# Decoder layer on eight cores: last pair with z after the scan, one sum of squares, and two output products as three F32R products

### What is the reference?

```python
# x (64, 64, 256), 48 heads of 64 channels, state 128
xn = _rms(x, norm_w)
z, xc, B, C, dt = jnp.split(xn @ in_proj_w.T, ...)
xc = silu(causal convolution of 4 taps over xc, started from conv_state)
# per head: h = dA * h + B_t (x) x_t ;  y_t = C_t . h + D * x_t
y = _rms(y, inner_norm_w)                       # mean of squares over all 3072 channels
out = (y * silu(z)) @ out_proj_w.T
x1 = _layernorm(x + (x + out))
# attention of each sequence over its 64 context rows, 32 heads of 8
q = rope(x1 @ Wq, pos); k, v = split(ctx @ Wkv); k = rope(k, pos)
x2 = _layernorm(x1 + softmax(q k^T / sqrt(8)) v @ Wout + bout)
gate = silu(x2 @ Wg); up = x2 @ Wu
return _layernorm(x2 + (gate * up) @ Wd)        # hidden 704
```

### Which lines change?

- `PAIRS` is 24, so the last pair is pair 23. In it TensorE does `initial` and `scan` first, then one product for centring the queries' weights, and only then `gate_in`.
- The squares of the last pair are added to `ssq` by GpSimd like all others (ahead of the second `keys`), and TensorE makes one product per tile with `ones` instead of two.
- The output products of pairs 21 and 22 are made as three F32R products. ScalarE rounds the high parts of `wo` and `yz`; GpSimd makes the low part of `wo`, VectorE that of `yz`.
- The two blocks of the queries' weights are added on VectorE, centred by one product, and the result is added in place into `wq`, between `y` and the gate of the last pair; `wqc` goes.
- Three tiles, not two, of the last output product stand ahead of the first residual transposes. The query transposes of tile 0 stand ahead of the residual transposes of tile 1. On GpSimd the order becomes `keys(1)`, `values(0)`, root, `keys(2)`.
- The counters of the layer norms are one semaphore.

The diff, cut to its core:

```diff
 XW_STEP, FW_STEP = 1, 2
+SPLIT_OUT = (PAIRS - 3, PAIRS - 2)
 FULL = HID // P
...
         dmv = sb("dmv", [R_ALL, BATCH, 2, T // 2], F32R)
+        acc_start = end()
         acc = sb("acc", [P, PRE, T])
         xl = sb("xl", [P, KT, T], F32R)
+        wx_raw_start = end()
         wx_raw = sb("wx_raw", [P, X_RAW, D])
...
+        sb, end = region(nc, wx_raw_start)
+        y_first = sb("y_first", [P, 2, T], F32R)
+        sb, end = region(nc, acc_start)
+        y_second = sb("y_second", [P, 2, T], F32R)
...
         v2 = sb("v2", [P, TILES, 2, X_PAIRS, V_COLS])
-        wqc = sb("wqc", [P, KT, D])
         x1_t = sb("x1_t", [P, KT, T])
...
+        wq_sum = k_raw[:, 0]
+        y_parts = ((y_first[:, 0], y_first[:, 1]), (y_second[:, 0], y_second[:, 1]))
...
                     pe.wait_ge(s["ce"], k)
+                if k == PAIRS - 1:
+                    pe.wait_ge(s["zh_lo"], k + 1)
                 c = slice(KT * P, ZH)
...
                     pe.wait_ge(s["v_sb"], 2)
+                if k in SPLIT_OUT:
+                    i = SPLIT_OUT.index(k)
+                    hi, lo = y_parts[i]
+                    pe.wait_ge(s["wx_lo"], PAIRS + i + 1)
+                    pe.wait_ge(s["yz_lo"], i + 1)
+                    for t in ts:
+                        c = slice(t * P, (t + 1) * P)
+                        into = b_o[t // 2][:, t % 2 * D:(t % 2 + 1) * D]
+                        for y_part, w in ((hi, wx[:, i, 0]), (hi, wx[:, i, 1]), (lo, wx[:, i, 0])):
+                            last = pe.matmul(into, y_part[:, c], w, start=False, stop=False, skip_group_check=True)
+                    last.then_inc(s["p_out"], 1)
+                    return
                 for t in ts:
...
                 v_proj(t)
+            def centre_queries():
+                pe.wait_ge(s["xw_in"], 16 * 5)
+                pe.wait_ge(s["wq_sum"], 1)
+                pe.wait_ge(s["k_sb"], CT)
+                pe.matmul(bank[0][:, 0:D], less_mean[:], wq_sum, start=True, stop=True).then_inc(s["p_mean"], 1)
             for k in range(PAIRS):
-                if k:
+                if k == PAIRS - 1:
+                    initial(k)
+                    scan(k)
+                    centre_queries()
                     gate_in(k)
-                    for i in batch_after(k - 1)[3:]:
-                        difference(i)
-                scan(k)
-                if k:
-                    initial(k)
+                else:
+                    if k:
+                        gate_in(k)
+                        for i in batch_after(k - 1)[3:]:
+                            difference(i)
+                    scan(k)
+                    if k:
+                        initial(k)
                 if k + 1 < PAIRS:
...
             pe.wait_ge(s["y"], PAIRS)
-            for i, (src, done, n) in enumerate(((ssq[:], "ssq", PAIRS - 1), (sq[:, (PAIRS - 1) % 2], "sq", PAIRS))):
-                pe.wait_ge(s[done], n)
-                for t in range(TILES):
-                    last = pe.matmul(bank[4][:, t:t + 1], src[:, t * P:(t + 1) * P], ones[:], start=i == 0 and t == 0, stop=i == 1,
-                                     skip_group_check=True)
+            pe.wait_ge(s["ssq"], PAIRS)
+            for t in range(TILES):
+                last = pe.matmul(bank[4][:, t:t + 1], ssq[:, t * P:(t + 1) * P], ones[:], start=True, stop=True)
             last.then_inc(s["p_sum"], 1)
...
-            pe.wait_ge(s["xw_in"], 16 * 5)
-            for kt in range(KT):
-                last = pe.matmul(bank[5][:, 0:D], less_mean[:], wq[:, kt], start=kt == 0, stop=kt == KT - 1)
-            last.then_inc(s["p_sum"], 1)
+            out_proj(PAIRS - 1, range(2, 3))
...
                 pe.wait_ge(s["r1"], t + 1)
-                if t == 1:
-                    pe.wait_ge(s["wqc"], KT)
                 for kt in range(KT):
...
                     last = pe.matmul(bank[4 + t][:, 0:D], x1_t[:, kt, t * P:(t + 1) * P],
-                                     wqc[:, kt], start=kt == 0, stop=kt == KT - 1)
+                                     wq[:, kt], start=kt == 0, stop=kt == KT - 1)
                 last.then_inc(s["p_q"], 1)
...
             r1_to_channels(0)
-            out_proj(PAIRS - 1, range(2, TILES))
+            out_proj(PAIRS - 1, range(3, TILES))
             q_product(0)
...
             v_proj(3)
+            queries(0)
             r1_to_channels(1)
-            queries(0)
             r1_to_channels(2)
...
+            def round_wo(i):
+                k = SPLIT_OUT[i]
+                act.wait_ge(s[f"wo_in{k % O_RAW}"], 16 * (k // O_RAW + 1))
+                act.wait_ge(s["p_x"], PAIRS - X_SPLIT + i + 1)
+                act.activation(wx[:, i, 0], wo_raw[:, k % O_RAW], ACT.Copy).then_inc(s["wx_hi"], 1)
+            def round_y(i):
+                k = SPLIT_OUT[i]
+                act.wait_ge(s["gate"], k + 1)
+                if i == 0:
+                    act.wait_ge(s["wx_lo"], PAIRS)
+                else:
+                    act.wait_ge(s["p_xt"], PAIRS - 2)
+                act.activation(y_parts[i][0], yz[:, k % 2], ACT.Copy).then_inc(s["yz_hi"], 1)
...
                     square(k - 1)
+                if k - 1 in SPLIT_OUT:
+                    round_y(SPLIT_OUT.index(k - 1))
+                if k == PAIRS - 1:
+                    square(k)
                 if k:
...
                         decay(i)
-            square(PAIRS - 1)
+                if k + 1 in SPLIT_OUT:
+                    round_wo(SPLIT_OUT.index(k + 1))
...
+            def rest_y(i):
+                k = SPLIT_OUT[i]
+                dve.wait_ge(s["yz_hi"], i + 1)
+                if i == 1:
+                    dve.wait_ge(s["p_xt"], PAIRS - 1)
+                dve.tensor_tensor(y_parts[i][1], yz[:, k % 2], y_parts[i][0].bitcast(F32), ALU.subtract).then_inc(s["yz_lo"], 1)
...
                     rest_zh(k + 1)
+                if k == PAIRS - 2:
+                    rest_y(0)
                 dve.wait_ge(s["p_init"], k + 1)
...
                 dve.wait_ge(s["ce"], k + 1)
-                if k == 0:
-                    dve.wait_ge(s["p_in"], 1)
+                if k in (0, PAIRS - 1):
+                    dve.wait_ge(s["p_in"], k + 1)
                 if k >= 2:
...
+                if k == PAIRS - 1:
+                    dve.wait_ge(s["p_mean"], 1)
+                    for kt in range(KT):
+                        dve.tensor_tensor(wq[:, kt], bank[0][:, 0:D], wq[:, kt], ALU.add).then_inc(s["wqc"], 1)
                 dve.wait_ge(s["y"], k + 1)
...
                                          ALU.mult).then_inc(s["gate"], 1)
+                if k == PAIRS - 2:
+                    dve.wait_ge(s["xw_in"], 16 * 5)
+                    dve.wait_ge(s["krope"], TILES)
+                    dve.tensor_tensor(wq_sum, wq[:, 0], wq[:, 1], ALU.add).then_inc(s["wq_sum"], 1)
+                    rest_y(1)
                 if k - 1 in W_AT:
...
                 if t == 2:
-                    dve.wait_ge(s["p_out"], PAIRS + 1)
+                    dve.wait_ge(s["p_out"], PAIRS + 2)
                 dve.scalar_tensor_tensor(r1[:, t], b_o[t // 2][:, (t % 2) * D:(t % 2 + 1) * D], ry[:, t:t + 1], r1[:, t],
...
             variance(r1[:, 0:1], st6[:, 0:1], mv[:, 0:1], rl[:, 0:1], 1, "ln", 0, "ln_var")
-            dve.wait_ge(s["p_sum"], 2)
-            for kt in range(KT):
-                dve.tensor_tensor(wqc[:, kt], bank[5][:, 0:D], wq[:, kt], ALU.add).then_inc(s["wqc"], 1)
             residual(1)
...
                 dve.wait_ge(s["xr"], n + 1)
-                variance(xr[:].unsqueeze(1), st6[:, n:n + 1], mv[:, n:n + 1], rl[:, n:n + 1], 1, "xln", X_LN * n, "xvar")
+                variance(xr[:].unsqueeze(1), st6[:, n:n + 1], mv[:, n:n + 1], rl[:, n:n + 1], 1, "ln", 2 * TILES + X_LN * n, "xvar")
...
                 dve.wait_ge(s["fr"], 1)
-                variance(r1[:, 0:2], st6[:, 0:2], mv[:, 0:2], rl[:, 0:2], 2, "fln", 0, "xvar")
+                variance(r1[:, 0:2], st6[:, 0:2], mv[:, 0:2], rl[:, 0:2], 2, "ln", 4 * TILES, "xvar")
...
                 variance(down_banks[1][t - 2][:, 0:D].unsqueeze(1), st6[:, t:t + 1], mv[:, t:t + 1], rl[:, t:t + 1], 1,
-                         "fln", 2 * t, "xvar")
+                         "ln", 4 * TILES + 2 * t, "xvar")
...
+            def rest_wo(i):
+                pool.wait_ge(s["wx_hi"], PAIRS + i + 1)
+                pool.tensor_tensor(wx[:, i, 1], wo_raw[:, SPLIT_OUT[i] % O_RAW], wx[:, i, 0].bitcast(F32), ALU.subtract
+                                   ).then_inc(s["wx_lo"], 1)
             for k in range(PAIRS):
+                if k == PAIRS - 2:
+                    rest_wo(0)
+                if k == PAIRS - 1:
+                    rest_wo(1)
                 if k + W_AHEAD < PAIRS:
...
                     keys(0)
-                    keys(1)
+                    sum_squares(k)
...
-            keys(2)
+            keys(1)
+            values(0)
             pool.wait_ge(s["ln_var"], 2)
```

(8 more changed lines are left out.)

### What did one profiled run look like?

The page is one execution under the profiler, slowest core; times in us unless marked ns, Lnnn a source line. Parts: engine busy times, 40 slices in busy tenths (PEclk is TensorE's granted clock), DMA queues, the critical chain, the costliest instruction groups (busy, mean ns, idle before and its releaser), DMA issues.

```text
span 258.5 us, 6208 instructions; the slowest of 8 cores (256.5 to 258.5 us)
## 1 busy us (share of the span) xinstructions
PE 245.7 (95%) x2305; PEld 202.5 (78%) x2305; DVE 207.4 (80%) x358; ACT 161.9 (63%) x323; POOL 177.5 (69%) x182
## 2 busy tenths in 40 slices
PE   8799889999999999999999999998998899999993
PEld 8677567888888888888888887776876788899992
DVE  0699986899989987898698989997379898747475
ACT  4678976644885588648845695345326878943440
POOL 2498992799999974998399949995865785301011
PEclk9999999999999999999999999999999999999999
DMA  6862898655846473524253421500000000000002
GB/s 140 234 188 49 149 176 206 179 148 159 203 124 165 127 194 106 148 80 142 71 141 85 126 65 52 134 21 3 0 4 0 3 3 0 6 0 3 1 3 81
DMA packets 19272, 24.03 MB, mean 93 GB/s; under 512 B 3954, under 2 KB 16214, under 8 KB 19242
## 3 DMA queue, kind: packets, MB, share of 16 engines
q1 hardware_dynamic: 18538, 22.94, 34.6%
q10 hardware_dynamic: 704, 0.69, 1.1%
HBM read 22.80 MB, written 0.82 MB: 91 GB/s over the span
## 4 chain that ended last, share of the span: by engine, by line
PE 76%; DVE 12%; ACT 4%; issue 3%; DMA 3%; POOL 1%; SPq 1%; POOLq 0%; ACTq 0%
PE psum L447 35%; PE psum L559 14%; PE psum L538 5%; PE psum L511 3%; PE psum L820 3%; PE psum L769 3%; DMA norm_c<-norm_w 3%; PE psum L805 3%; DVE acc L1263 3%; PE psum L792 1%; PE psum L838 1%; PE psum L494 1%; DVE mx L1406 1%; ACT e_sb L932 1%; PE psum L591 1%
## 5 line engine op out<-in xcount | busy, mean ns | idle before, releaser
L1263 DVE SCALAR_TENSOR_TENSOR acc<-psum,par,acc 128x504 f32<-128x504 f32 (+2 forms) x72 | 52.8, 733 | 7.0 <-ACT acc L939 5.1
L559 PE MATMUL psum<-wo_raw,yz 128*128 128x256 f32 x192 | 45.6, 379 | 0.0
L559 PEld LDWEIGHTS psum<-wo_raw,yz 128*128 128x128 f32 x192 | 35.7, 189 | 5.1
L447 PE MATMUL psum<-xh,zh 128*128 128x512 f32 x96 | 37.7, 434 | 1.9 <-DVE yz L1317 1.6
L447 PE MATMUL psum<-xh,wx 128*128 128x512 f32 x96 | 36.0, 415 | 0.0
L1561 POOL TENSOR_TENSOR e_sb<-e_sb,gd 128x512 f32<-128x512 f32 x24 | 33.5, 1396 | 1.8
L1537 POOL TENSOR_TENSOR wx<-wx_raw,wx 128x256 fp32r<-128x256 f32 x24 | 19.2, 804 | 21.3 <-ACT wx L917 21.0
L1553 POOL TENSOR_TENSOR gd<-g_sb,dd 128x512 f32<-128x512 f32 x24 | 31.4, 1308 | 0.5
L1625 POOL TENSOR_TENSOR ssq<-ssq,sq 128x512 f32<-128x512 f32 x22 | 30.6, 1392 | 1.5 <-ACT sq L1028 1.5
L1533 POOL TENSOR_TENSOR rl<-rl,mhalf 128x1 f32<-128x1 f32 (+2 forms) x9 | 5.7, 628 | 36.8 <-DVE rl L1367 36.8
L1032 ACT ACTIVATE psum<-psum 128x512 f32<-128x512 f32 x24 | 14.0, 582 | 23.4 <-PE psum L447 23.4
(11 more groups left out here) (199 smaller groups left out, 610.7 us busy)
## 6 DMA issues: line engine op xcount, KB each, us to landing
eb<-ec_rows SPq DMA_DIRECT2D x22, 256.0 KB, 4.5
zr_raw<-zr SPq DMA_DIRECT2D x24, 192.0 KB, 3.8
wx_raw<-wx SPq DMA_DIRECT2D x24, 128.0 KB, 4.0
wo_raw<-wo SPq DMA_DIRECT2D x24, 128.0 KB, 2.4
raw<-f_w SPq DMA_DIRECT2D x4, 352.0 KB, 4.5
raw_d<-f_wd SPq DMA_DIRECT2D x3, 256.0 KB, 3.5
eb<-ec_rows SPq DMA_DIRECT2D x4, 128.0 KB, 3.8
out<-xo SPq DMA_DIRECT2D x4, 128.0 KB, 1.7
```

The lines of the kernel that those rows point to most:

```text
L447: last = pe.matmul(into, lhs, rhs, start=i == 0, stop=i == len(parts) - 1)
L559: last = pe.matmul(b_o[t // 2][:, t % 2 * D:(t % 2 + 1) * D], yz[:, k % 2, t * P:(t + 1) * P], wo_raw[:, k % O_RAW], start=k == 0 and t % ...
L1263: dve.scalar_tensor_tensor(a3[:, :, j:S], x3[:, :, 0:S - j], par[:, k, TAPS - 1 - j:TAPS - j], a3[:, :, j:S], ALU.mult, ALU.add).then_inc( ...
```

### How long did it take before?

| | |
|---|---|
| time, median of 3 runs | 260.58 us (260.07 to 261.07) |
| profiled execution, its own time | 260.26 us |
| span of its slowest core (5) | 258.5 us |
| spans of all cores | 256.5 to 258.5 us |
| mean granted clock of TensorE, core 5 | 1.000 |
| busy: PE, PEld, DVE, ACT, POOL | 95%, 78%, 80%, 63%, 69% |
| chain that ended last | PE 76%, DVE 12%, ACT 4%, issue 3%, DMA 3%, POOL 1% |

### What happened to the run time?

Run time went up by 0.59%.

The changed kernel takes 262.65 us (median of 20 runs, 261.54 to 263.77), the kernel before 260.73 us over as many runs. The ratio is 1.0059 with a 95% interval of 1.004 to 1.0079: slower by 0.6%, where 259.1 us had been forecast. (The medians are 1.92 us or 0.7% apart, which lies inside the interval.) In some executions, of the kernel before too (its slowest here took 290.94 us), two or more cores ran at a mean granted clock of 0.81 to 0.89 and took over 270 us; such executions are left out of all ratios, and such cores out of all averages.

The account below looks back on a forecast made before the run. TensorE was taken as the bound up to the first attention scores: 0.87, 0.62 and 0.67 make 2.16 us off, 0.6 given back, leaving 1.5; 260.58 less 1.5 gives 259.1 us, range 257.9 to 260.8.

Parts of the forecast that it names:

- 0.6 us of cost for all that the change adds: Up to the first scores: 0.6 us given back from the 2.16 us gain, for VectorE's later ce and squares through GpSimd.
- the split gains 0.31 us a pair: Output products of two pairs: twelve F32R products take 1.42 us against 1.73 in F32, 0.62 us together.
- the last `ce` comes half a microsecond late: VectorE, last pair: a remainder and the query-weight sum put ce about half a microsecond later than the moved initial product allows.
- the remaining products cover the squares' way through GpSimd: Last pair: TensorE's remaining z and output products, 1.4 us each, cover most of GpSimd's 1.28 us addition.
- the halved sum: TensorE's sum of squares: dropping eight columns for the last pair's own squares saves half of 1.73 us, 0.87.
- the hidden centring: Centring of the queries' weights: two additions, 0.67 us on the chain, move ahead into the wait for the last z.
- TensorE to set the pace up to the scores: Last z product to first scores: one TensorE chain, broken only by VectorE's centring; what is taken off arrives there.
- Behind the first scores nothing changed: After the first scores: TensorE nearly always busy, so nearly all of the 1.5 us gain lasts to the end.
- The counter-case: Pairs 21 to 23: TensorE waits about 1.4 us per split product and for the sum, 262.0 us; slower had 0.13.

### Why was the prediction wrong?

**The main cause.** The split of the output products of pairs 21 and 22 costs 2.38 us ahead of the first attention scores, where 0.62 us of gain had been put down for it, and 0.6 us of cost for all that the change adds. With those two products back as F32 and all else of the change kept, the kernel took 260.93 us, 0.9994 of the kernel before, and the stretch from the transposes of pair 22 to the first scores fell from 24.03 to 21.65 us (22.30 before the change). TensorE stood still twice in it (core 5; over the cores the two waits add up to 2.47 us on average): 1.56 us ahead of pair 21's product, whose low part came late, and 1.18 us ahead of the sum of squares, since the second low part held up what the last squares are made from. It is where the added operations stand that costs, more than the split as such: with two places in the queues of VectorE and GpSimd exchanged and the split kept, the stretch took 22.41 us.

**Step that failed: the split gains 0.31 us a pair.** TensorE's part of it was nearly right: twelve F32R products run from 180.23 to 181.74, 1.51 us, against 1.73 before, a gain of 0.22. But the sum charged nothing for the time at which their operands are ready. The low part of pair 21's `yz` was done at 180.09, when TensorE had been through with all else since 178.67.

**Step that failed: the last `ce` comes half a microsecond late.** `ce` is VectorE's first step from the last pair's PSUM to its squares. VectorE's remainders, the subtractions that make the low parts, were taken as short. They took 1.21 and 1.32 us, and the remainder of `zh` (the z weights) before them 1.63 instead of 0.55, each beside an addition or subtraction of GpSimd that reads SBUF. With GpSimd's two remainders of `wo` left out (and so missing from the output), two of the three took 0.55 and 0.68 us, and the first wait shrank from 1.56 to 0.49 us. The price stood in the trace of the kernel before: the remainder of `zh` one pair earlier started at 171.45, beside GpSimd's addition at 171.43, and took 1.68 us; two pairs earlier it took 1.69 to 1.71 on all eight cores. How long the first wait is goes with the scaling of the down projection's weights just ahead of these remainders on VectorE: 0.69 or 0.70 us on the two cores where it took 2.1 us, 1.56 to 1.58 on the five where it took 2.98 or 2.99. The Trainium skill (SBUF — State Buffer, Who interferes with whom) says that a VectorE instruction with two SBUF inputs takes its second through a read interface that it shares with GpSimd, and that this sharing is an exclusive lock. The trace agrees: 1.63 us against 0.55 for the same operation. It also agrees with the other half of that section of the Trainium skill, by which a VectorE instruction with at most one SBUF input, outside the 2-port modes, does not contend with GpSimd: `ce`, which has one of its operands in PSUM, took 0.68 us beside GpSimd's `keys` and 0.69 in the kernel before.

**Step that failed: the remaining products cover the squares' way through GpSimd.** The last `ce` started at 184.14, 1.5 us behind the end of the last initial product that it reads (182.60), because the second remainder stood ahead of it; this is the half microsecond of the forecast, tripled. The squares and GpSimd's 1.27 us addition followed, and TensorE waited 1.18 us. With that remainder behind the last `y`, and the squares ahead of `keys(0)` on GpSimd, VectorE stood idle for 0.22 us ahead of `ce` and the wait was gone. (GpSimd's `keys` ended only 0.29 us behind the squares in the changed kernel, so its exchange is the small part.) With the last squares summed by TensorE as before, the wait was gone as well and the kernel took 260.85 us.

**What the prediction left out: the clock.** Behind the wait ahead of the sum the granted clock fell to the 1.2 GHz level on five of eight cores, and the stretch from the sum to the scores took 8.74 to 9.11 us on them against 8.06 to 8.08 on the others. With products without use in both waits no clock fell, and the mean of this stretch went from 8.56 to 8.02 us. By that the clock is worth 0.54 us on average in one execution; by the mean span of a core over all executions (259.30 and 259.11 us) it is 0.19. As the time stayed at 262.46 us, the waits are the larger part.

**What held, and at what size.** With the two products back as F32, the rest of the change did gain: 0.65 us up to the first scores, and 0.61 us of a core's mean span over all executions (257.02 against 257.63 us). From the sum to the scores the cores with an undisturbed clock took 8.07 us in the changed kernel instead of 9.12, a gain of 1.05 where 0.87 and 0.67 had been forecast for the halved sum and the hidden centring. The prediction took TensorE to set the pace up to the scores but for the centring. But the chain of the kernel before has two more stretches of other engines there: VectorE with the residual and its statistics from 188.50, ahead of the centring, and ScalarE from 193.52 to the scores. The chain of the kernel before, core 5:

```profile
188.50 0.49 DVE r L1350
...
193.52 0.60 ACT v_rest L1036
...
194.40 0.29 ACT q_t L1097
```

So a product taken away there does not come off the path in full. In the changed kernel TensorE still waits, 0.27 us for the queries' rotation and 0.53 for the transposed queries, where it waited 0.25 and 0.58 before. And 0.56 us went back ahead of the sum even with the two products as F32 (7.93 us from the transposes of pair 23 to the sum, 7.37 before): the centring product now stands there, 0.35 us, for which the forecast had put nothing, and on five cores a wait of 0.24 to 0.26 us for the squares. Behind the first scores nothing changed (63.76 and 63.81 us), as forecast. The counter-case that the prediction named, waits for `yz`'s parts and for the squares, with 262.0 us, is what happened, only with one wait at a split product instead of two; it had been given the least weight.

**The sum, redone.** From the transposes of pair 23 to the sum of squares 2.58 us more on average, 2.47 of it the two waits; behind it 0.56 less with the fallen clock; 0.28 less between the transposes of pairs 22 and 23, where two cores of the kernel before had a wait of 0.90 us for `yz` that the changed one shows on none. Together 1.73 us, against 1.92 between the medians.

**Open.** What makes the scaling of the down projection's weights take 2.1 us on some cores and 2.98 on others, beside GpSimd's doubling of the residual input, was not tried. With the late remainder and the squares ahead of `keys` the mean span of 16 cores was 257.52 us against 257.67 before; its time was not measured. With the two products back as F32, the time outside the slowest core's span grew from 1.83 to 2.62 us (medians) for no reason that the runs show, and hides the gain.

### What carries over to other kernels?

When work is moved off TensorE by rounding an operand, price when the low part is ready and not only what the products save: list each added operation on its engine's queue, with the operation that waits behind it. Then look in the trace at hand for the same kind of operation beside a busy neighbour: here it stood one pair earlier, at three times its other duration. Two-operand remainders on VectorE beside additions on GpSimd are to be priced at the duration that the trace shows with both engines busy, here two to three times the other. A late remainder belongs behind whatever feeds the longer chain: moving one past the last `ce` and `y`, with the squares ahead of `keys`, took 1.6 us off the way to the first scores.

### What did the runs show of the hardware that was not expected?

- The same VectorE subtraction of 128x384 elements with both operands in SBUF took 0.55 us or 1.63 us, by whether GpSimd was at an addition when it started; one of 128x512 took 0.68 or 1.21 to 1.32 us. In the run with the late remainder one of 128x512 started 0.02 us ahead of a GpSimd subtraction: it took 0.68 us, and GpSimd's 1.80 instead of 1.27.
- A single wait of TensorE was followed by a fall of its granted clock on some cores, and the same wait by none on another. With GpSimd's remainders of `wo` left out three cores had one wait, of 1.04 or 1.05 us, ahead of the sum of squares; two of them fell to about 0.50. In the changed kernel core 1 had waits of 1.57 and 1.19 us and kept 1.00, core 0 had 0.70 and 1.18 us and fell. The wait ahead of pair 21's product alone, 1.56 to 1.58 us on seven cores with the later one gone, was followed by no fall.
- Over all executions and cores, 80 of the changed kernel's 160 mean granted clocks are 0.993 or less, against 8 of 212 of the kernel before, 3 of 78 with the last squares summed by TensorE, and none of 48 with both waits filled.
